# First stage of a fused four-block kernel: x in the order of pairs 0, 2, 1, 3, and the norm constants and the logits in two passes

## What was changed

The loads of x go in the order of pairs 0, 2, 1, 3; the first constants and the first pack of weights go between pair 2 and pair 1; the four later loads (bands, second pack, remaining constants, select) are issued once pair 1 has landed. The averaging, the variance, Ln and Exp, and the scaling of `simW` are done once for pairs 0 and 2 and once for pairs 1 and 3. On VectorE the first of these passes stands ahead of the statistics of pairs 1 and 3. TensorE makes the half of the logits that belongs to pairs 0 and 2 after the first pass, the other half after the second. The warm matmuls are moved and their numbers changed (2 on pair 0, 2 on pair 2, one each on pair 0, 3 and 0 later). In later stages only the counts waited for grow by one; that hunk is left out.

```diff
@@ -326,15 +326,38 @@
             dve_link(eng, V.tensor_tensor(pk[:, :, 1], pk[:, :, 0], pk[:, :, 0], ALU.mult))
             V.tensor_tensor(pk[:, :, 1], pk[:, :, 1], mv[:, :, 1], ALU.add).then_inc(gn_sums, 1)
 
+        def passed(a, i):
+
+            return a[:, :].rearrange("p (q i) -> p q i", i=2)[:, :, i]
+
+        def first_var_dve(eng, i):
+
+            eng.wait_ge(gn_avg, i + 1)
+            avg = PS[:, 7, 4 * i:4 * i + 4].rearrange("p (g s) -> p g s", s=2)
+            dve_link(eng, V.tensor_copy(passed(gm, i), avg[:, :, 0]))
+            dve_link(eng, V.tensor_tensor(passed(gt, i), passed(gm, i), passed(gm, i), ALU.mult))
+            V.tensor_tensor(passed(gv, i), avg[:, :, 1], passed(gt, i), ALU.subtract).then_inc(gn_var, 1)
+
+        def first_act(eng, i):
+
+            eng.wait_ge(gn_var, i + 1)
+            act_link(eng, S.activation(passed(gv, i), passed(gv, i), ACT.Ln, bias=K["eps"]))
+            S.activation(passed(ga, i), passed(gv, i), ACT.Exp, scale=-0.5).then_inc(gn_rstd, 1)
+
+        def first_pe(eng, i):
+            eng.wait_ge(gn_sums, i + 1)
+            E.matmul(PS[:, 7, 4 * i:4 * i + 4], K["gnavg"], mv[:, i:PAIRS:2, :], start=True,
+                     stop=True).then_inc(gn_avg, 1)
+
         def gn_var_dve(eng, i):
-            eng.wait_ge(gn_avg, i + 1)
+            eng.wait_ge(gn_avg, i + 2)
             avg = PS[:, 7, 0:8].rearrange("p (g s) -> p g s", s=2)
             dve_link(eng, V.tensor_copy(gm[:, :], avg[:, :, 0]))
             dve_link(eng, V.tensor_tensor(gt[:, :], gm[:, :], gm[:, :], ALU.mult))
             V.tensor_tensor(gv[:, :], avg[:, :, 1], gt[:, :], ALU.subtract).then_inc(gn_var, 1)
 
         def gn_shift_dve(eng, i):
-            eng.wait_ge(gn_rstd, i + 1)
+            eng.wait_ge(gn_rstd, i + 2)
             ins = V.scalar_tensor_tensor(gb[:, :], gm[:, :], -1.0, ga[:, :], ALU.mult, ALU.mult)
             ins.then_inc(gb_ready[i], 1)
             eng.wait_ge(gb_ready[i], 1)
...
@@ -361,46 +384,61 @@
             V.tensor_scalar(dst[0], dst[1], gaO[:, 0:1], gbO[:, 0:1], ALU.mult, ALU.add).then_inc(xg_ready[i], 1)
 
         def own_pe(eng, i):
-            eng.wait_ge(gn_sums, i + 1)
+            eng.wait_ge(gn_sums, i + 2)
             E.matmul(PS[:, 7, 0:2], K["gnavg2"], mvO[:, :], start=True, stop=True).then_inc(gn_avg, 1)
 
         def own_act(eng, i):
-            eng.wait_ge(gn_var, i + 1)
+            eng.wait_ge(gn_var, i + 2)
             act_link(eng, S.activation(gaO[:, :], gvO[:, :], ACT.Ln, bias=K["eps"], scale=-1.0))
             S.activation(gaO[:, :], gaO[:, :], ACT.Exp, scale=-0.5).then_inc(gn_rstd, 1)
 
         def gn_pe(eng, i):
-            eng.wait_ge(gn_sums, i + 1)
-            a = pk if i else mv
-            E.matmul(PS[:, 7, 0:8], K["gnavg"], a[:, :, :], start=True, stop=True).then_inc(gn_avg, 1)
+            eng.wait_ge(gn_sums, i + 2)
+            E.matmul(PS[:, 7, 0:8], K["gnavg"], pk[:, :, :], start=True, stop=True).then_inc(gn_avg, 1)
 
         def gn_act(eng, i):
 
-            eng.wait_ge(gn_var, i + 1)
+            eng.wait_ge(gn_var, i + 2)
             act_link(eng, S.activation(gv[:, :], gv[:, :], ACT.Ln, bias=K["eps"]))
             S.activation(ga[:, :], gv[:, :], ACT.Exp, scale=-0.5).then_inc(gn_rstd, 1)
 
 
         def load_x_sync(eng):
             xv = inp["x"].rearrange("(g b) c h w -> (b c) g (h w)", b=2)
-            for g in range(PAIRS - 1):
-                eng.dma_start(x[:, g, :], xv[:, g, :]).then_inc(load_x[g], 16)
+            eng.dma_start(x[:, 0, :], xv[:, 0, :]).then_inc(load_x[0], 16)
+            eng.dma_start(x[:, 2, :], xv[:, 2, :]).then_inc(load_x[2], 16)
+            eng.dma_start(cst[:, :FIRST_CONST], inp["consts"][:, :FIRST_CONST]).then_inc(load_c, 16)
+            eng.dma_start(pa[:, :], inp["pack_a"]).then_inc(load_a, 16)
+            eng.dma_start(x[:, 1, :], xv[:, 1, :]).then_inc(load_x[1], 16)
             eng.dma_start(x[:, PAIRS - 1, 0:HALF], xv[:, PAIRS - 1, 0:HALF]).then_inc(load_x[PAIRS - 1], 16)
             eng.dma_start(x[:, PAIRS - 1, HALF:T], xv[:, PAIRS - 1, HALF:T]).then_inc(load_x3, 16)
-            eng.dma_start(cst[:, :FIRST_CONST], inp["consts"][:, :FIRST_CONST]).then_inc(load_c, 16)
-            eng.dma_start(pa[:, :], inp["pack_a"]).then_inc(load_a, 16)
+            eng.wait_ge(load_x[1], 16)
             eng.dma_start(taps[:, :, :, :].rearrange("p h r w -> p (h r w)"), inp["band"]).then_inc(load_band, 16)
             eng.dma_start(pb[:, :], inp["pack_b"]).then_inc(load_b, 16)
             eng.dma_start(cst[:, FIRST_CONST:], inp["consts"][:, FIRST_CONST:]).then_inc(load_rest, 16)
             eng.dma_start(sel[:, :, :], inp["select"].rearrange("p (n m) -> p n m", n=N8)).then_inc(load_s, 16)
 
 
-        def warm_pe(eng):
-
-            for g, n in enumerate(WARM):
-                eng.wait_ge(load_x[g], 16)
-                for _ in range(n):
-                    E.matmul(PS[:, 5, :], x[:, g, 0:P], x[:, g, 0:HALF], start=True, stop=True)
+        def warm(g, n):
+
+            for _ in range(n):
+                E.matmul(PS[:, 5, :], x[:, g, 0:P], x[:, g, 0:HALF], start=True, stop=True)
+
+        def logits(i):
+
+            for small in (True, False):
+                for hf in range(2):
+
+                    row0, src = 1 + hf, hf * (H // 2 - 1) * W
+                    cut = HALF - row0 * W
+                    n = (H // 2 + 1) * W - cut if small else cut
+                    for q in range(QUADS):
+                        g, r0 = 2 * q + i, 64 * hf + 32 * q
+                        o = PS[r0:r0 + 32, 1, 0:n] if small else PS[r0:r0 + 32, 0, row0 * W:HALF]
+                        a = src + cut if small else src
+                        ins = E.matmul(o, simWs[:, g, :], x[:, g, a:a + n], start=(i == 0), stop=(i == 1),
+                                       tile_position=(0, r0), skip_group_check=True)
+            return ins
 
         def keep_warm(n, bank):
 
...
@@ -408,13 +446,23 @@
                 E.matmul(PS[:, bank, :], sel[:, 0, :], sel[:, 0:HALF // P, :], start=True, stop=True)
 
         def gn0_pe(eng):
+            eng.wait_ge(load_x[0], 16)
+            warm(0, 2)
+            eng.wait_ge(load_x[2], 16)
+            warm(2, 2)
             eng.wait_ge(load_c, 16)
-            gn_pe(eng, 0)
+            first_pe(eng, 0)
             eng.wait_ge(load_a, 16)
             eng.wait_ge(qs_ready, 1)
 
             E.matmul(PS[:, 6, 0:HEADS], A["wk"][0:DH, :], qs[:, :], start=True, stop=True).then_inc(simw_ps, 1)
-            E.matmul(PS[:, 5, :], x[:, 0, 0:P], x[:, 0, 0:HALF], start=True, stop=True)
+            warm(0, 1)
+            eng.wait_ge(simWs_ready, 1)
+            logits(0)
+            eng.wait_ge(load_x[PAIRS - 1], 16)
+            warm(PAIRS - 1, 1)
+            first_pe(eng, 1)
+            warm(0, 1)
 
         def gn0_dve(eng):
 
...
@@ -428,37 +476,41 @@
 
             def squared(g):
                 return V.scalar_tensor_tensor(mv[:, g, 1:2], mv[:, g, 0:1], mv[:, g, 0:1], mv[:, g, 1:2], ALU.mult, ALU.add)
-            for g in range(PAIRS):
+            def pair_stats(g):
                 eng.wait_ge(load_x[g], 16)
                 V.bn_stats(st[:, g, 0, :], x[:, g, 0:HALF])
                 if g == PAIRS - 1:
                     eng.wait_ge(load_x3, 16)
-                ins = V.bn_stats(st[:, g, 1, :], x[:, g, HALF:T])
-                if g < PAIRS - 2:
-                    dve_link(eng, ins)
-                    dve_link(eng, aggregated(g))
-                    squared(g)
-            dve_link(eng, ins)
-            aggregated(PAIRS - 2)
-            dve_link(eng, aggregated(PAIRS - 1))
-            squared(PAIRS - 2)
-            squared(PAIRS - 1).then_inc(gn_sums, 1)
-            V.tensor_copy(m0[:, :], mv[:, :, 0])
-            V.tensor_scalar(shift[:, :], mv[:, :, 0], -1.0, None, ALU.mult).then_inc(shift_ready, 1)
+                dve_link(eng, V.bn_stats(st[:, g, 1, :], x[:, g, HALF:T]))
+                dve_link(eng, aggregated(g))
+                return squared(g)
+
+            def scaled(i):
+                return V.tensor_tensor(simWs[:, i:PAIRS:2, :], simW[:, i:PAIRS:2, :],
+                                       ga[:, i:PAIRS:2].unsqueeze(2).broadcast_to([P, 2, 32]), ALU.mult)
+            pair_stats(0)
+            pair_stats(2).then_inc(gn_sums, 1)
             eng.wait_ge(load_a, 16)
             V.tensor_scalar(qs[:, :], A["qT"][0:DH, :], float(DH) ** -0.5, None, ALU.mult).then_inc(qs_ready, 1)
-            gn_var_dve(eng, 0)
-            dve_link(eng, V.tensor_reduce(rmax[:, :], A["rel72"].rearrange("p (h j) -> p h j", j=WIN), axis=AXX, op=ALU.max))
-            V.tensor_tensor(vW[:, :, :], A["vT"].unsqueeze(1).broadcast_to([P, 2, DH]),
-                            K["mask2"].unsqueeze(2).broadcast_to([P, 2, DH]), ALU.mult)
-            V.tensor_scalar(rmax[:, :], rmax[:, :], -HEADROOM, None, ALU.add)
+            first_var_dve(eng, 0)
             eng.wait_ge(simw_ps, 1)
+            eng.wait_ge(load_c, 16)
```

(38 more changed lines are left out.)

## The program it belongs to

```python
def _gn(v, G=32, eps=1e-05):        # mean and variance over 2 channels x 32 x 32 of one image
    g = v.reshape(B_, G, C_ // G, H_, W_)
    m = jnp.mean(g, axis=(2, 3, 4), keepdims=True)
    s = jnp.var(g, axis=(2, 3, 4), keepdims=True)
    return ((g - m) / jnp.sqrt(s + eps)).reshape(v.shape)

def _L0_conv_ref(x, queries, rel_pos_bias, w_kv, w_out):     # 8 heads, window 3 x 3
    kv = jnp.einsum('cd,bdxy->bcxy', w_kv, x)
    k, v = (kv[:, :DIM_HEAD], kv[:, DIM_HEAD:])
    sim = jnp.einsum('hld,bdxy->bhlxy', queries * scale, k)
    sim_u = _unfold(sim, mask_value, H, W) + rel_pos_bias
    attn = jax.nn.softmax(sim_u, axis=3)
    out = jnp.einsum('bhljxy,bdjxy->blhdxy', attn, _unfold(v, 0.0, H, W))
    ...

x = x + _L0_conv_ref(_gn(x), ...)
x = x + _L1_conv_ref(_gn(x), ...)
x = x + _L2_conv_ref(_gn(x), ...)
x = x + _L3_conv_ref(_gn(x), ...)
```

## Baseline

| what | value |
|---|---|
| time, median of 2 runs | 202.95 us (202.86 to 203.03) |
| the profiled execution's own time | 201.81 us |
| its span on the slowest core (core 5) | 200.0 us |
| spans of the eight cores | 193.7 to 200.0 us |
| PE busy | 167.6 us (84%) |
| DVE busy | 144.7 us (72%) |
| ACT busy | 103.6 us (52%) |
| POOL busy | 86.3 us (43%) |
| busy tenths of DVE, first 8 slices of 5 us | 0 7 7 6 9 9 8 9 |
| busy tenths of PE, first 8 slices of 5 us | 0 8 9 9 8 9 8 9 |
| mean busy share of the DMA engines, first 4 slices, tenths | 5 9 9 1 |
| median time from issue to landing, whole pair of x | 6.3 us |

### Profiler output for the unedited kernel

How to read it: one execution, slowest core, us unless ns; L and a number is a source line. 1 busy time by engine, 2 the same in 40 slices (tenths; PEclk the granted TensorE clock), 3 DMA queues, 4 the chain that set the end, 5 groups by cost and what they waited for, 6 DMA issues and landing times. The chain is left out here.

```text
span 200.0 us, 3031 instructions; the slowest of 8 cores (193.7 to 200.0 us)
## 1 busy us (share of the span) xinstructions
PE 167.6 (84%) x1146; PEld 72.7 (36%) x1146; DVE 144.7 (72%) x224; ACT 103.6 (52%) x184; POOL 86.3 (43%) x61
## 2 busy tenths in 40 slices
PE   0899898999999979989999999866647466879982
PEld 0343444222222216775344434344324243323430
DVE  0776998799989998473432089989999999952511
ACT  2002496695687694430035698577674655701240
POOL 1000069999995720030004514688776757600000
PEclk9999999999999999995599999999999999999999
DMA  5991000000000000000030003300000000000002
GB/s 152 265 310 54 3 0 5 0 2 3 0 0 3 0 0 0 3 3 2 0 106 0 0 2 81 80 0 0 0 0 3 0 0 0 0 0 0 3 0 52
DMA packets 2478, 5.67 MB, mean 28 GB/s; under 512 B 416, under 2 KB 672, under 8 KB 2464
## 3 DMA queue, kind: packets, MB, share of 16 engines
q1 hardware_dynamic: 2384, 5.35, 9.3%
q10 hardware_dynamic: 80, 0.13, 0.2%
HBM read 4.43 MB, written 0.26 MB: 23 GB/s over the span
## 5 line engine op out<-in xcount | busy, mean ns | idle before, releaser
L1707 POOL TENSOR_TENSOR hc<-hS,cs 128x1024 f32<-128x1024 f32 x15 | 35.2, 2350 | 14.2 <-PE PS L1513 9.2
L705 POOL TENSOR_TENSOR uS<-eS,vS 128x1024 f32<-128x1024 f32 x14 | 27.1, 1981 | 25.9 <-DVE uS L998 25.9
L1698 DVE TENSOR_TENSOR_SCAN hS<-da,PS 128x1024 f32<-128x1024 f32 x16 | 36.6, 2287 | 1.8 <-ACT da L1622 0.4
L1513 PE MATMUL PS<-cst,hc 128*128 128x128 f32 x104 | 14.2, 279 | 15.3 <-POOL hc L1707 15.3
L1629 ACT ACTIVATE cs<-PS 128x1024 f32<-128x1024 f32 x15 | 15.4, 1024 | 15.6 <-PE PS L1507 15.6
L1008 DVE TENSOR_TENSOR on<-PS,rden 128x1024 f32<-128x1024 f32 x16 | 19.4, 1214 | 2.8 <-PE PS L930 2.1
L1017 DVE STREAM_TRANSPOSE oT<-on 128x1024 f32<-128x1024 f32 x16 | 19.9, 1245 | 0.6
L1690 DVE TENSOR_TENSOR PS<-dtu,PS 128x1024 f32<-128x1024 f32 x16 | 19.4, 1211 | 1.0 <-PE PS L1492 0.9
L1513 PEld LDWEIGHTS PS<-cst,hc 128*128 128x128 f32 x104 | 11.2, 140 | 21.4 <-POOL hc L1707 21.2
L1622 ACT ACTIVATE da<-dt,An 128x1024 f32<-128x1024 f32 x16 | 18.3, 1141 | 0.0
L797 ACT ACTIVATE uS<-uS 64x1024 f32<-64x1024 f32 x16 | 16.4, 1054 | 0.6
(11 more groups left out here) (304 smaller groups left out, 266.5 us busy)
## 6 DMA issues: line engine op xcount, KB each, us to landing
x<-in_x SPq DMA_DIRECT2D x3, 512.0 KB, 6.3
x<-in_x SPq DMA_DIRECT2D x2, 256.0 KB, 8.4
cst<-in_consts SPq DMA_DIRECT2D x1, 512.0 KB, 10.2
rope<-in_rope SPq DMA_DIRECT2D x1, 512.0 KB, 3.2
pb<-in_pack_b SPq DMA_DIRECT2D x1, 414.0 KB, 9.1
taps<-in_band SPq DMA_DIRECT2D x1, 256.0 KB, 8.5
sel<-in_select SPq DMA_DIRECT2D x1, 256.0 KB, 10.1
stack<-xhi SPq DMA_DIRECT2D x4, 64.0 KB, 3.4
```

What stands on the lines that cost most here:

```text
L705: G.tensor_tensor(*weighted(k, hh), ALU.mult).then_inc(u_pool, 1)
L1513: ins = E.matmul(PS[:, BK_Y + i // 4, (i % 4) * P:(i % 4 + 1) * P], a[:, i * P:(i + 1) * P], K["ident"], is_transpose=True, start=(first a ...
L1698: V.tensor_tensor_scan(hS[:, n % RING, :], da[:, n % RING, :], banks(b_bank(n)), 0.0, ALU.mult, ALU.add).then_inc(scan_done, 1)
L1707: G.tensor_tensor(hc[:, n % HC_RING, :], hS[:, n % RING, :], cs[:, n % CS_RING, :], ALU.mult).then_inc(hc_done, 1)
```

## Measured

The edit cost 0.69% of the run time.

| what | before | changed kernel |
|---|---|---|
| time, median | 202.66 us (42 runs) | 203.36 us (43 runs) |
| ratio to before | | 1.0069, 95% interval 1.0048 to 1.0091 |
| span of cores whose granted clock averaged 0.985 or more, median | 195.5 us | 197.5 us |
| share of cores with a lower average clock | 39% and 45% (23 and 13 runs) | 50% |

A forecast was written before the change was run, and what follows sets the result against it. Taken as bound by VectorE until the logits start: sums at 15.6 us, second chain 2.2, remaining logits 1.0, ending near 18.9 instead of 17.74, so about 1.2 us slower: 204.2 us, range 202.9 to 206.3.

The forecast's parts named there:

- The end and the direction: Whole kernel: maximum of the logits about 1.2 us later, reaching the end, so slower, 204.2 us.
- The stage was taken for bound by VectorE: Until the logits start, VectorE's statistics bound, not the transfers; sums of all pairs at 15.6 us instead of 12.99.
- the loads were written off as harmless: Start: constants move ahead of pairs 1 and 3, but both should be there before VectorE asks; no cost given.
- wanted later than they land: Held-back later loads: they are needed only after they have landed; no cost given.
- The wait for the first averaging: After the sums of pairs 0 and 2: averaging taken as 0.7 us, against 1.12 us before, partly queued behind warm matmuls.
- the 4.0 us of the sum: Start of pairs 1 and 3: sums at 9.9 us, averaging 0.7, means to scaled weights 1.5, so about 12.1 us.
- The second chain: After the sums of all pairs at 15.6 us: second averaging chain of about 2.2 us, ending near 17.8 us.
- the remaining half of the logits: After the second chain: remaining logits take 1.0 us, ending near 18.9 us, about 1.2 us later than 17.74.
- All of it reaches the end: Behind the logits: everything waits for the maximum and the scaled value weights, so the 1.2 us should reach the end.
- The faster case: Start: x lands sooner, first chain shrinks, maximum starts 0.5 us sooner than before: 202.4 us; no separate chance given.
- the slower case: Remaining logits: TensorE runs them at half rate after its gaps, another 1 to 2 us; no separate chance given.

## Review

### Why the prediction was right, and where its steps were off

**The main cause.** The change makes VectorE's statistics of the last two pairs late, by more than the early half of the logits gives back. The sums of all pairs are ready 8.2 us after the landing of the second pair instead of 4.9 us; the logits give back 1.15 us; cores that kept their clock (a mean granted clock of 0.985 or more, called undisturbed here) span 197.5 us instead of 195.5. Two things each make the statistics late, and they overlap. The constants and the first pack, 0.33 MB, are issued ahead of the third pair: this alone, in the kernel before, moved the third pair's statistics from 1.7 to 4.0 us behind the second's and the undisturbed cores from 195.5 to 197.5 us. (1.5 us of it is the late pair, by the cores with a mean clock of 0.995 or more; the rest goes with TensorE's clock, which fell during the logits on more of the cores.) And the first pass stands ahead of those statistics in VectorE's program: in the changed kernel they start 1.5 us (median of eight cores) after the third pair has landed. Undoing one of the two did not bring the time back. With the statistics moved ahead of the first pass VectorE waited for the third pair instead, and the undisturbed cores were still at 197.3 us (there, too, the clock fell during the logits, on five of eight cores). With the old schedule of loads in the changed kernel (all of x, then the constants and the pack) they went to 199.2 us. Both undone with the logits still in two halves was not run; an estimate from the rows, 4.9 us to the sums and 4.03 us from there to the maximum with the two passes behind each other, gives 8.9 us against 9.2 on cores of the kernel before that kept their clock, so there was little to win. The Trainium skill, Perfetto Trace Analysis, section Tensor Engine Instruction, says that VectorE is strictly first in, first out; with the old schedule of loads VectorE stood 3.39 us at a small instruction that waited for the first pack, with statistics to do behind it, which agrees. The Trainium skill, DMA: Bandwidth & Descriptors, section Queues, rings and completion order, says that each DMA engine consumes descriptors in ring order; the third pair's statistics, which wait for their data and start 2.3 us later once 0.33 MB is put ahead, agree too.

**The end and the direction: right.** The forecast was 1.2 us slower, 204.2 us from a base of 202.95. Measured were 202.66 and 203.36 us as medians and a ratio of 1.0069, which is 1.4 us.

**The stage was taken for bound by VectorE, with the data there before VectorE asks: true in the record, but incomplete.** In the changed kernel pairs 1 and 3 had landed when VectorE came to them. But the loads were written off as harmless, and alone they cost the undisturbed cores 2.0 us. The third pair was there 3.4 us after the second (median of eight cores, by the first load that waits for it), not within 1.7 us as on most cores before; it came in time only because VectorE was late itself. That the four loads held back until pair 1 has landed are wanted later than they land was right: no engine waited for one of them on any core.

**The wait for the first averaging (of pairs 0 and 2) was mis-sized.** I took 0.7 us from the last sum to the copy of the means; its median over eight cores was 1.56 us, and 1.58 on core 3, as the two warm matmuls on pair 2 were still running (their weight loads were 0.85 us apart at first and 0.43 us from 10.64 us on). With one of them removed the median was 0.74 us, and the undisturbed cores ended 0.7 us sooner. So the third pair's statistics started 4.7 us after the second's landing, not the 4.0 us of the sum, and the sums came at 8.2 instead of 7.5.

**The second chain (averaging to scaled weights, for the last two pairs) and the remaining half of the logits: right.** Forecast 2.2 us and 1.0 us; on core 3 1.86 us (17.10 to 18.96) and 1.12 us.

**All of it reaches the end: right on undisturbed cores, which lost 2.0 us, not for the slowest.** The time is the slowest core's, and in every listed run of both kernels (38 before, 44 of the changed one) that was a core with a mean clock below 0.985. Cores with a mean clock of 0.966 to 0.98 went from 199.5 to 200.5 us, 1.0 us only. Together this gave 1.4 us, near the 1.2 us forecast. That is luck in part: two misses met, a stage undersized by 0.7 us (sums at 8.2 us, not 7.5) and slowest cores that lost less than the others. As far as two such cores of the kernel before can show, they lost less in the stage itself, not behind it. From the landing of the second pair to the maximum, cores below 0.985 took 9.7 and 10.4 us before and 10.8 to 11.3 us with the change (seven cores of two executions); cores above took 9.2 us before and 11.8 us with the change (medians). Behind the maximum, cores of 0.972 and 0.973 took 182.0 to 182.2 us in both kernels. And in the changed kernel the wait for the first averaging was 1.1 to 1.6 us on the first kind of core and 1.5 to 3.0 us on the other.

**The rivals.** The faster case needed x to land sooner and the first chain to shrink. The third pair landed later, as said, and the chain grew; at its 202.4 us the case would also have lain below the stated range, which began at 202.9. TensorE at half rate in the remaining logits, the slower case, wasn't there either: they took 1.12 us for 16 matmuls, against 2.04 us for 32 before, and from the sums to the maximum all sixteen cores of two executions took 3.1 us. It is a real rival all the same: in each of the five experiments that altered a kernel, and on one core of the kernel before, logits did run at the lower clock on some of the cores.

### What to carry to other kernels

Before a small dependent pass is put among long independent pieces of an in-order engine, add its whole round trip through the other engines, queued warm-up work included: it is idle time for everything behind it. Small loads moved ahead of a big one are paid for by the big one, so ask which comes to bind. And where the time is that of the slowest of eight cores, look at the undisturbed cores by themselves: here constants moved ahead made the undisturbed cores 2.0 us slower and the time 0.6% better, and only the cores' own spans told the two apart. Look at the granted clock by stretches, too, before a difference is put down to the edit: a short fall in one stage hides in a mean clock of 0.988.

### What the runs showed of the hardware that was not expected

The granted clock of TensorE falls to half, 1.2 GHz, at about the same places of the program (in the profiled executions between 12 and 22 us, from 88 to 106 us and from 126 to 140 us, and again at the very end), but on some cores only. The changed kernel's core 3 and core 2 by stretches (us; busy time of PE, PEld, DVE, ACT, POOL with instructions; granted clock; DMA share, GB/s):

```profile
80.00:90.00 10.00, 9.50 (x152) 7.92 (x151) 5.76 (x38) 4.73 (x12) 0.33 (x1) 1.00 0.01 2
90.00:92.00 2.00, 1.30 (x15) 1.08 (x15) 1.44 (x8) 0.47 (x2) 1.23 (x2) 1.00 0.03 8
92.00:100.00 8.00, 8.00 (x27) 3.57 (x27) 3.48 (x19) 0.61 (x3) 0.00 (x0) 0.54 0.00 1
```

```profile
80.00:90.00 10.00, 9.37 (x143) 7.94 (x142) 5.32 (x35) 4.61 (x13) 1.56 (x2) 1.00 0.01 2
90.00:92.00 2.00, 1.43 (x9) 0.82 (x9) 1.68 (x10) 0.22 (x1) 0.00 (x0) 1.00 0.05 12
92.00:100.00 8.00, 7.54 (x46) 3.72 (x45) 4.81 (x22) 1.79 (x7) 0.40 (x5) 1.00 0.20 66
```

TensorE was busy 9.5 and 9.4 of the 10 us ahead, and 1.3 and 1.4 of the next 2 us, with one gap of 0.70 us on each core. Yet on the first core the clock fell to 0.54 on average over the last stretch and 27 matmuls were begun in the 8 us in which the other began 46. Cores with a mean clock of 0.966 to 0.98 span 4.0 us more than undisturbed ones in the kernel before (199.5 against 195.5) and 3.0 us more in the changed one (200.5 against 197.5). The share of cores below 0.985 was 39% and 45% before and 50% with the change, but 4% with nothing but the constants moved ahead in the kernel before. That kernel differs only in its loads at the start, and its 7 runs without such a core took 200.35 to 201.06 us, its 3 runs with one 202.64 to 203.92 us. Which cores lose the clock near 90 us goes with the start in the two kernels compared. On each core the weight loads of the warm matmuls are first 0.85 us apart and then 0.43 us. In the two profiled executions of the changed kernel this change came at most 4.4 us after the first matmul on the seven cores that later lost the clock near 90 us and 5.0 to 6.1 us after it on the nine that kept it. In the kernel before it was the other way round: 5.9 and 6.1 us on the two that lost it, 3.3 to 4.3 us on the six that kept it. With the constants moved ahead in the kernel before there was no such split. How the first 20 us come to bear on the clock at 90 us was not tried and stays open.
